# Layer 1's relative scores: copied out of PSUM by ScalarE, added by GpSimd, one unit further ahead

## The chip, the cores and the metric

One core of a Trainium2 chip runs the whole program, a four-layer decoder, in one launch. The metric is the device time of that launch in microseconds; less is better.

## The reference

Twelve residual blocks follow each other: three in each of four layers. The change touches `softmax_attention`, which three of them use: layer 0's self attention, layer 1's cross attention and layer 2's cross attention. Only layer 1's has relative scores:

```python
def _L1_xattn_ref(query, key, value, attention_mask, Wq, bq, Wk, bk, Wv, bv, rel_table):
    ...
    q = _split_heads(query @ Wq + bq, b)
    k = _split_heads(key @ Wk + bk, b)
    v = _split_heads(value @ Wv + bv, b)
    scores = jnp.einsum('bhqd,bhkd->bhqk', q, k)
    ...
    rel_k = rel_table[dist]
    scores = scores + jnp.einsum('bhqd,qkd->bhqk', q, rel_k)
    scores = scores / jnp.sqrt(jnp.asarray(HEAD_DIM, scores.dtype))
    scores = scores + attention_mask
    probs = jax.nn.softmax(scores, axis=-1)
    ctx = jnp.einsum('bhqk,bhkd->bhqd', probs, v)
```

64 sequences of 64 tokens, 128 features, 16 heads of 8, all in float32.

## The kernel before

The residual stream, the normalised stream and the weights stay in SBUF. Each block is a stage of its own with a barrier around it; inside a stage each engine has its own program, written out by hand, and waits on semaphores. Nothing reorders the instructions: what stands first in an engine's program runs first.

`softmax_attention` works on *units*. A unit is two sequences: 128 rows (64 queries of two sequences) by 16 heads x 64 keys, so a tile of 128x1024 float32. Four units make a group of 512 tokens. Layers 0 and 1 have one source of keys and values, so a *phase* is one group (8 phases, 32 units); layer 2 has two sources (16 phases, 64 units). `step(it, m, j, u)` is what an engine does around unit `m`, the `u`-th (0 to 3) of phase `j`; `turns` writes the steps of the first phase out, then loops, then writes the last ones out.

For one unit:

- TensorE, `scores_mm`: 8 products into PSUM banks 2 to 5. There is one such buffer, so the next unit's scores wait for the semaphore `s_read`.
- VectorE, `centre`: in layer 1 it first adds the relative scores (tile `l1x_rel`, loaded by SP's DMA queue, two buffers) to the scores in PSUM and writes `l1x_probs` (L566), which frees the scores; then the maximum over the keys (L570) and its subtraction (L572). In layers 0 and 2 there is no add, and maximum and subtraction read the scores from PSUM.
- ScalarE, `exp`: the exponential in place (L495).
- VectorE, `total`: the sum (L578) and its reciprocal (L580).
- GpSimd, `normalise`: multiplies by the reciprocal in place (L316).
- TensorE, `turn`: 8 transposes into banks 6 and 7 (L365); ScalarE, `evacuate`, copies them to SBUF (L499); TensorE, `values`: the products with the values (L387).
- VectorE, `context` and `residual`: once a group.

Each group also needs its queries, keys and values: a product on TensorE (`query` L394, `key` L398, `value` L403, the last in two halves), ScalarE's move of the result into a spread layout (L469, L489), and a copy of the value source by GpSimd (`stage`, L309). Bank 0 serves all of these in turn, one of them in each of the four slots `u`.

The engines run ahead of each other by fixed distances. In step `m` TensorE does the scores of unit `m + 4`, VectorE the sum of `m + 2` and the centring of `m + 4`, ScalarE the exponential of `m + 3`, GpSimd the multiplication of `m + 2`:

```python
def step(it, m, j, u):
    if more(it, m + 2):
        normalise(it, m + 2)
    if u in (0, 2) and more_phases(it, j + 1):
        pool.wait_ge(v_mm, count(phase(it, j) * 2 + (u // 2 + 1)))
        stage(it, j + 1, u // 2)
```

## Time and profile before

| what | us |
|---|---|
| median of 3 runs | 2818.95 (2815.3 to 2821.3) |
| the profiled execution's own time | 2811.04 |
| its span, from the first to the last instruction | 2809.3 |
| VectorE busy in the span | 1717.1 |
| GpSimd busy in the span | 405.2 |

The times of the rows below count from the span's start. Durations come from one profiled execution. Layer 0's attention lies at about 35 to 198 us, layer 1's cross attention at 643 to 828, layer 2's at 1320 to 1603.

### The profile page before, as it was taken

The page shows a single profiled execution, that of the slowest core. Times are in us where ns is not written, and L with a number is a line of the kernel's source. Part 1 is how long each engine was busy: PE and PEld are TensorE (multiplying, and loading weights), DVE is VectorE, ACT ScalarE, POOL GpSimd, SP SyncE. Part 2 cuts the span into 40 slices and gives each one's busy share as a digit, 9 for nine tenths or more (in the row PEclk, how much of TensorE's full clock was granted, in tenths as well). Part 3 has the DMA queues.
Part 4 walks back from the last instruction along what each step waited for, and adds up shares of the span by engine and source line. Part 5 has one row for each costly group of instructions (what it writes and reads, how often), then busy time and mean ns, then how long its engine had stood idle before and what let it go on. Part 6 is the DMA issues. An engine that isn't in the chain of part 4 may idle for free. (4 is left out here: it accounts for less than half of the span.)

```text
span 2809.3 us, 43578 instructions
## 1 busy us (share of the span) xinstructions
PE 2336.1 (83%) x14882; PEld 1239.3 (44%) x14882; DVE 1717.1 (61%) x2188; ACT 1094.0 (39%) x1811; POOL 405.2 (14%) x342
## 2 busy tenths in 40 slices
PE   6987977795667879996788879999877866899999
PEld 3654334333443334443666544444344344444444
DVE  4976158766973487354999735555556167645555
ACT  4764453304552433344677622222432432322222
POOL 1430020012430000000455400000000020400000
PEclk7999989897997989797999979999977977899999
DMA  4000000074321200000000011111100000033332
GB/s 178 1 2 4 0 0 1 1 225 114 105 54 53 69 0 0 0 0 0 2 2 2 2 30 51 49 51 50 62 0 0 0 1 0 0 104 106 105 107 91
DMA packets 49819, 113.95 MB, mean 41 GB/s; under 512 B 6624, under 2 KB 6624, under 8 KB 48992
## 3 DMA queue, kind: packets, MB, share of 16 engines
q1 hardware_dynamic: 49696, 112.24, 12.9%
q8 instruction: 86, 1.41, 0.2%
q14 instruction: 37, 0.30, 0.0%
HBM read 92.81 MB, written 19.40 MB: 40 GB/s over the span
## 5 line engine op out<-in xcount | busy, mean ns | idle before, releaser
L833 PE MATMUL banks<-h_normed,weights_experts 128*128 (+1 forms) x512 | 264.3, 598 | 10.1 <-PEq L55 10.1
L836 PE MATMUL banks<-h_normed,weights_experts 128*128 (+1 forms) x512 | 263.2, 596 | 0.0
L913 DVE TENSOR_TENSOR l2f_multiplied<-l2f_activated,banks 128x512 f32<-128x512 f32 x128 | 87.9, 687 | 148.7 <-PE banks L836 148.7
L913 DVE TENSOR_TENSOR l3f_multiplied<-l3f_activated,banks 128x512 f32<-128x512 f32 x128 | 87.9, 686 | 146.7 <-PE banks L836 146.7
L869 ACT ACTIVATE l3f_activated<-banks 128x512 f32<-128x512 f32 x128 | 76.4, 597 | 258.9 <-PE banks L833 258.9
L869 ACT ACTIVATE l2f_activated<-banks 128x512 f32<-128x512 f32 x128 | 76.4, 597 | 258.9 <-PE banks L833 258.9
L127 PE MATMUL banks<-x_residual,weights_first 128*128 128x512 f32 (+1 forms) x192 | 120.4, 740 | 49.8 <-PEq L55 49.8
L833 PEld LDWEIGHTS banks<-h_normed,weights_experts 128*128 128x128 f32 x512 | 98.1, 192 | 133.2 <-issue 133.2
L836 PEld LDWEIGHTS banks<-h_normed,weights_experts 128*128 128x128 f32 x512 | 97.9, 191 | 124.0 <-issue 124.0
L316 POOL TENSOR_TENSOR l2x_probs<-l2x_probs,l2x_small 128x1024 f32<-128x1024 f32 x64 | 121.8, 1904 | 135.1 <-DVE l2x_small L580 135.1
L842 PE MATMUL banks<-l3f_hidden,weights_experts 128*128 128x512 f32 x256 | 131.5, 595 | 5.4 <-DVE l3f_hidden L920 5.4
L842 PE MATMUL banks<-l2f_hidden,weights_experts 128*128 128x512 f32 x256 | 131.5, 595 | 5.4 <-DVE l2f_hidden L920 5.4
L175 DVE TENSOR_TENSOR h_normed<-x_residual,banks (+1 forms) x96 | 65.6, 684 | 78.9 <-PE banks L127 78.6
L181 DVE TENSOR_TENSOR h_normed<-h_normed,banks (+1 forms) x96 | 66.1, 688 | 67.1 <-ACT banks L160 67.1
L1577 PE MATMUL banks<-l2a_xn,l2e_diagonals 128*128 128x512 f32 (+3 forms) x240 | 100.1, 581 | 7.3 <-ACT l2e_diagonals L1562 7.3
L920 DVE TENSOR_TENSOR l3f_hidden<-l3f_multiplied,l3f_gates_spread 128x512 f32<-128x512 f32 x128 | 88.6, 692 | 7.4
L127 PEld LDWEIGHTS banks<-x_residual,weights_first 128*128 128x128 f32 x192 | 43.8, 235 | 110.1 <-issue 110.1
L920 DVE TENSOR_TENSOR l2f_hidden<-l2f_multiplied,l2f_gates_spread 128x512 f32<-128x512 f32 x128 | 88.6, 692 | 6.0
L157 ACT ACTIVATE banks<-banks,weights_first (+1 forms) x128 | 83.7, 654 | 17.4 <-PE banks L132 17.4
L1622 DVE SCALAR_TENSOR_TENSOR banks<-l2a_xn,l2e_kernel,banks 128x3008 f32<-128x3008 f32 (+46 forms) x47 | 85.7, 1823 | 1.7
L354 PE MATMUL banks<-l2x_keys_spread,l2x_queries_spread 32*128 32x128 f32 x1024 | 48.6, 306 | 43.0 <-DVE l2x_probs L572 36.3
L570 DVE TENSOR_REDUCE l2x_small<-banks 128x16 f32<-128x1024 f32 x64 | 75.2, 1175 | 14.5 <-PE banks L354 14.5
(458 smaller groups left out, 4821.3 us busy)
## 6 DMA issues: line engine op xcount, KB each, us to landing
l3f_gates_spread<-l3f_gate_rows SPq DMA_DIRECT2D x128, 256.0 KB, 3.5
relative_scores<-l1r_rows SPq DMA_DIRECT2D x64, 256.0 KB, 3.9
l1x_rel<-relative_scores SPq DMA_DIRECT2D x64, 256.0 KB, 3.8
l2f_gates_spread<-l2f_gate_rows SPq DMA_DIRECT2D x64, 256.0 KB, 3.4
l1f_gates_spread<-l1f_gate_rows SPq DMA_DIRECT2D x64, 128.0 KB, 3.0
weights_shared<-packed_shared SPq DMA_DIRECT2D x1, 4255.0 KB, 22.9
weights_experts<-packed_l3f SPq DMA_DIRECT2D x1, 3472.0 KB, 11.2
weights_experts<-packed_l2f SPq DMA_DIRECT2D x1, 3076.0 KB, 29.6
```

Source lines behind the costliest of these rows:

```text
L127: nc.tensor.matmul(k.ps[:, c], mean_w, src[:, c]).then_inc(mean_ready, 1)
L157: nc.scalar.activation(v, v, ACT.Ln, bias=eps).then_inc(logged, 1)
L316: nc.gpsimd.tensor_tensor(p, p, small[:, 2, m % 4].unsqueeze(2).broadcast_to([128, H, S]), ALU.mult).then_inc(p_ready, 1)
L570: nc.vector.tensor_reduce(mx, raw, AX.X, ALU.max).then_inc(max_ready, 1)
L833: m = nc.tensor.matmul(k.bank(i % 2), w1, hg)
L836: nc.tensor.matmul(k.bank(2 + i % 2), w3, hg).then_inc(rest_mm, 1)
L842: m = nc.tensor.matmul(k.bank(6), chunks[i][3], final(chunks[i])[:, i % 2], start=(i == 0), stop=(i == n - 1 and tail is None))
L869: ins = nc.scalar.activation(a[:, i % 2], k.bank(i % 2), func)
L913: nc.vector.tensor_tensor(m1[:, i % 2], a[:, i % 2], k.bank(2 + i % 2), ALU.mult)\
L920: nc.vector.tensor_tensor(m2[:, i % 2], (m1 if w3 is not None else a)[:, i % 2], spread[:, sel % RING], ALU.mult).then_inc(hidden, 1)
L1577: m = nc.tensor.matmul(k.ps[:, first:(g + 1) * GW], diag[:, j % DIAGS], xn[:, first - j * S:(g + 1) * GW - j * S], start=(j == 0), stop=(j ...
L1622: m = nc.vector.scalar_tensor_tensor(o, src, kern[:, j:j + 1], o, ALU.mult, ALU.add)
```

## The change

For layer 1 alone (`rel is not None`): a new tile `raw` (two buffers of 128x1024 in SBUF). ScalarE copies the scores from PSUM into it (`take`), which now frees the scores. GpSimd adds the relative scores to it in place, in two halves of 128x512 (`relative`), and raises a new semaphore `added`. VectorE's `centre` waits for that and takes maximum and subtraction from `raw`; its own add is gone. Its subtraction also waits until the turn four units back has read the buffer of `probs` that it writes. SP loads the next relative scores after `added`. TensorE's scores, ScalarE's copy and GpSimd's add run 5 units ahead instead of 4.

For all three stages: the slots of query, key and value products move. Key: slot 1 to 0. Query: 2 to 1. Value, first half: 3 to 2. Value, second half: slot 0 of its own group to slot 3 of the group before. GpSimd's copies of the value source go from slots 0 and 2 to 0 and 1. The first instructions of each stage are reordered alike.

```diff
+    AHEAD = 5 if rel is not None else 4
...
+            raw = st.sb(tag + "_raw_scores", [128, 2, H, S])
...
-                            sp.wait_ge(s_read, count(i * 2 + (p + 1)))
+                            sp.wait_ge(added, count(i * 2 + (p + 1)))
...
+                def relative(it, m):
+                    pool.wait_ge(rel_loaded[m % 2], count(it * (16 * NU) + 32 * (m // 2 + 1)))
+                    pool.wait_ge(s_read, count(unit(it, m) + 1))
+                    of_unit = raw[:, m % 2].rearrange("p (r b h) s -> p r b (h s)", r=NQ, b=2)
+                    for b in range(2):
+                        x = nc.gpsimd.tensor_tensor(of_unit[:, :, b], of_unit[:, :, b],
+                                                    relb[:, m % 2, b].rearrange("p (r c) -> p r c", r=NQ), ALU.add)
+                    x.then_inc(added, 1)
...
                 def step(it, m, j, u):
                     if more(it, m + 2):
                         normalise(it, m + 2)
-                    if u in (0, 2) and more_phases(it, j + 1):
-                        pool.wait_ge(v_mm, count(phase(it, j) * 2 + (u // 2 + 1)))
-                        stage(it, j + 1, u // 2)
+                    if rel is not None and more(it, m + AHEAD):
+                        relative(it, m + AHEAD)
+                    if u < 2 and more_phases(it, j + 1):
+                        pool.wait_ge(v_mm, count(phase(it, j) * 2 + (u + 1)))
+                        stage(it, j + 1, u)
...
+                def take(it, m):
+                    act.wait_ge(s_mm, count(unit(it, m) + 1))
+                    if isinstance(it, int) and unit(it, m) < 2:
+                        pass
+                    else:
+                        act.wait_ge(centred, count(unit(it, m) - 1))
+                    nc.scalar.copy(raw[:, m % 2].rearrange("p (r h) s -> p r (h s)", r=NQ), scores).then_inc(s_read, 1)
...
                     if more(it, m + 3):
                         exp(it, m + 3)
+                    if rel is not None and more(it, m + AHEAD):
+                        take(it, m + AHEAD)
                     if more(it, m + 1):
                         evacuate(it, m + 1)
...
-                    raw = by_head(scores)
-                    dve.wait_ge(s_mm, count(n + 1))
                     if rel is not None:
-                        dve.wait_ge(rel_loaded[m % 2], count(it * (16 * NU) + 32 * (m // 2 + 1)))
-                        extra = relb[:, m % 2].rearrange("p b (r c) -> p r b c", r=NQ)
-                        nc.vector.tensor_tensor(prob[:, m % 4].rearrange("p (r b h) s -> p r b (h s)", r=NQ, b=2),
-                                                by_seq(scores), extra, ALU.add).then_inc(s_read, 1)
-                        dve.wait_ge(s_read, count(n + 1))
-                        raw = out
-                    nc.vector.tensor_reduce(mx, raw, AX.X, ALU.max).then_inc(max_ready, 1)
+                        given = raw[:, m % 2].rearrange("p (r h) s -> p r h s", r=NQ)
+                        dve.wait_ge(added, count(n + 1))
+                        if not isinstance(it, int) or n >= 4:
+                            dve.wait_ge(t_mm, count(n - 3))
+                    else:
+                        given = by_head(scores)
+                        dve.wait_ge(s_mm, count(n + 1))
+                    nc.vector.tensor_reduce(mx, given, AX.X, ALU.max).then_inc(max_ready, 1)
                     dve.wait_ge(max_ready, count(n + 1))
-                    nc.vector.tensor_tensor(out, raw, mx.unsqueeze(3).broadcast_to([128, NQ, NQ, S]), ALU.subtract)\
+                    nc.vector.tensor_tensor(out, given, mx.unsqueeze(3).broadcast_to([128, NQ, NQ, S]), ALU.subtract)\
                         .then_inc(centred if rel is not None else s_read, 1)
```

GpSimd's program at the beginning of layer 1's cross attention, before: the copies of the value source around the clearing of the value tile, then the multiplications.

```order
L309 COPY l1x_source_twice<-ctx_features 128x512
L323 MEMSET l1x_values_spread 128x2048
L309 COPY l1x_source_twice<-ctx_features 128x512
L316 TENSOR_TENSOR l1x_probs<-l1x_probs,l1x_small 128x1024 x3
L309 COPY l1x_source_twice<-ctx_features 128x512
L316 TENSOR_TENSOR l1x_probs<-l1x_probs,l1x_small 128x1024 x2
```

The same place after the change, where L319 is the multiplication and L327 the add:

```order
L312 COPY l1x_source_twice<-ctx_features 128x512
L335 MEMSET l1x_values_spread 128x2048
L312 COPY l1x_source_twice<-ctx_features 128x512
L327 TENSOR_TENSOR l1x_raw_scores<-l1x_raw_scores,l1x_rel 128x4x128 x4
L319 TENSOR_TENSOR l1x_probs<-l1x_probs,l1x_small 128x1024
L327 TENSOR_TENSOR l1x_raw_scores<-l1x_raw_scores,l1x_rel 128x4x128 x6
L319 TENSOR_TENSOR l1x_probs<-l1x_probs,l1x_small 128x1024 x2
L327 TENSOR_TENSOR l1x_raw_scores<-l1x_raw_scores,l1x_rel 128x4x128 x2
L312 COPY l1x_source_twice<-ctx_features 128x512
```

Two adds a unit are new: those of units 0 and 1 stand ahead of the first multiplication, those of units 2 to 4 ahead of the second; from then on each multiplication has one unit's adds behind it.

VectorE's program in the same stage, before: add, maximum and subtraction of one unit, sum and reciprocal of another, and so on.

```order
L566 TENSOR_TENSOR l1x_probs<-banks,l1x_rel 128x1024
L570 TENSOR_REDUCE l1x_small<-l1x_probs 128x16
L572 TENSOR_TENSOR l1x_probs<-l1x_probs,l1x_small 128x1024
L578 TENSOR_REDUCE l1x_small<-l1x_probs 128x16
L580 RECIPROCAL l1x_small<-l1x_small 128x16
```

After the change (L612 maximum, L614 subtraction, L620 sum, L622 reciprocal):

```order
L612 TENSOR_REDUCE l1x_small<-l1x_raw_scores 128x16
L614 TENSOR_TENSOR l1x_probs<-l1x_raw_scores,l1x_small 128x1024
L620 TENSOR_REDUCE l1x_small<-l1x_probs 128x16
L622 RECIPROCAL l1x_small<-l1x_small 128x16
L612 TENSOR_REDUCE l1x_small<-l1x_raw_scores 128x16
```

The add is gone, and maximum and subtraction read the new SBUF tile.

TensorE's program at the beginning of this stage, before (L354 scores, L365 turn, L394 query, L398 key, L403 value):

```order
L354 MATMUL banks<-l1x_keys_spread,l1x_queries_spread 128x128 x8
L403 MATMUL banks<-weights_shared,l1x_source_twice 128x128 x4
L398 MATMUL banks<-ctx_features,weights_shared 128x512
L354 MATMUL banks<-l1x_keys_spread,l1x_queries_spread 128x128 x8
L394 MATMUL banks<-h_normed,weights_shared 128x512
L354 MATMUL banks<-l1x_keys_spread,l1x_queries_spread 128x128 x8
L365 MATMUL banks<-weights_first,l1x_probs 128x128 x8
L354 MATMUL banks<-l1x_keys_spread,l1x_queries_spread 128x128 x16
```

And after (L374 scores, L385 turn, L414 query, L418 key, L423 value):

```order
L374 MATMUL banks<-l1x_keys_spread,l1x_queries_spread 128x128 x8
L423 MATMUL banks<-weights_shared,l1x_source_twice 128x128 x4
L374 MATMUL banks<-l1x_keys_spread,l1x_queries_spread 128x128 x8
L423 MATMUL banks<-weights_shared,l1x_source_twice 128x128 x4
L374 MATMUL banks<-l1x_keys_spread,l1x_queries_spread 128x128 x8
L418 MATMUL banks<-ctx_features,weights_shared 128x512
L385 MATMUL banks<-weights_first,l1x_probs 128x128 x8
L374 MATMUL banks<-l1x_keys_spread,l1x_queries_spread 128x128 x8
```

Unit 1's scores stand ahead of the second key product now, the second value product comes early, and unit 3's scores stand behind the first turn as before. Layers 0 and 2 begin in the same new order.

## Rows read from the trace of the kernel before

**Rows 1.** Busy time by stretches: a group of four units in layer 1.

```profile
core 0: us, PE busy (x) PEld busy (x) DVE busy (x) ACT busy (x) POOL busy (x), PEclk, DMA share, GB/s
715.00:736.00 21.00, 14.10 (x247) 10.29 (x246) 20.59 (x22) 12.37 (x21) 8.72 (x6) 1.00 0.38 101
```

**Rows 2.** Timeline of one unit in layer 1, all engines.

```profile
start us, us, engine line op out<-in xcount [idle before <-releaser]
...
720.25 1.22 DVE L566 TENSOR_TENSOR l1x_probs<-banks,l1x_rel 128x1024 f32<-128x1024 f32 x1
720.41 1.91 POOL L316 TENSOR_TENSOR l1x_probs<-l1x_probs,l1x_small 128x1024 f32<-128x1024 f32 x1 [2.63 <-DVE l1x_small L580]
...
721.51 1.22 DVE L570 TENSOR_REDUCE l1x_small<-l1x_probs 128x16 f32<-128x1024 f32 x1
...
722.76 1.23 DVE L572 TENSOR_TENSOR l1x_probs<-l1x_probs,l1x_small 128x1024 f32<-128x1024 f32 x1
...
723.90 1.21 DVE L578 TENSOR_REDUCE l1x_small<-l1x_probs 128x16 f32<-128x1024 f32 x1
...
724.99 0.99 ACT L499 COPY l1x_probs_turned<-banks 128x1024 f32<-128x1024 f32 x1
...
725.34 1.23 DVE L566 TENSOR_TENSOR l1x_probs<-banks,l1x_rel 128x1024 f32<-128x1024 f32 x1
```

**Rows 3.** Timeline of VectorE: adds of units 3 and 31, and the stage's last residual.

```profile
668.35 1.23 DVE L566 TENSOR_TENSOR l1x_probs<-banks,l1x_rel 128x1024 f32<-128x1024 f32 x1 [0.29 <-PE banks L354]
...
813.92 1.16 DVE L566 TENSOR_TENSOR l1x_probs<-banks,l1x_rel 128x1024 f32<-128x1024 f32 x1
...
826.93 0.75 DVE L587 SCALAR_TENSOR_TENSOR x_residual<-banks,weights_shared,x_residual 128x512 f32<-128x512 f32 x1 [5.90 <-PE banks L387]
```

**Rows 4.** Timeline of GpSimd: unit 2's multiplication, the copy behind it, the last two.

```profile
673.58 1.90 POOL L316 TENSOR_TENSOR l1x_probs<-l1x_probs,l1x_small 128x1024 f32<-128x1024 f32 x1 [3.55 <-DVE l1x_small L580]
675.43 0.61 POOL L309 COPY l1x_source_twice<-ctx_features 128x512 f32<-128x512 f32 x1
...
819.75 3.76 POOL L316 TENSOR_TENSOR l1x_probs<-l1x_probs,l1x_small 128x1024 f32<-128x1024 f32 x2 [3.76 <-DVE l1x_small L580]
```

**Rows 5.** Groups of instructions on GpSimd: count, busy us, mean ns.

```profile
L316 POOL TENSOR_TENSOR l1x_probs<-l1x_probs,l1x_small 128x1024 f32<-128x1024 f32 x32 | 60.9, 1903 | 108.9 <-DVE l1x_small L580 108.9
L202 POOL TENSOR_TENSOR x_residual<-x_residual,h_normed x24 | 30.5, 1269 | 232.3 <-DVE h_normed L186 110.7 <-DVE h_normed L181 75.7 <-DVE l3a_normed L186 45.9
```

**Rows 6.** Timelines of GpSimd and VectorE in layer 3's router, all tiles in SBUF.

```profile
2433.20 1.71 POOL L1038 TENSOR_TENSOR x_residual<-x_residual,l3f_route_shared_out 128x512 f32 x1
2434.88 1.71 POOL L1032 TENSOR_TENSOR l3f_route_shared_hidden<-l3f_route_shared_gate,l3f_route_shared_up 128x512 f32<-128x512 f32 x1
...
2452.64 1.26 POOL L1038 TENSOR_TENSOR x_residual<-x_residual,l3f_route_shared_out 128x512 f32 x1
2453.86 1.26 POOL L1032 TENSOR_TENSOR l3f_route_shared_hidden<-l3f_route_shared_gate,l3f_route_shared_up 128x512 f32<-128x512 f32 x1
...
2424.63 0.69 DVE L1108 TENSOR_TENSOR l3f_route_values<-l3f_route_values,l3f_route_group_chosen 128x512 f32<-128x512 f32 x1
...
2433.82 1.64 DVE L1080 TENSOR_TENSOR l3f_route_marks<-l3f_route_marks,weights_shared 128x512 f32<-128x512 f32 x1
```

**Rows 7.** Timeline in layer 2: GpSimd's multiplication and VectorE's subtraction from PSUM.

```profile
1438.31 1.90 POOL L316 TENSOR_TENSOR l2x_probs<-l2x_probs,l2x_small 128x1024 f32<-128x1024 f32 x1 [2.89 <-DVE l2x_small L580]
...
1439.34 1.23 DVE L572 TENSOR_TENSOR l2x_probs<-banks,l2x_small 128x1024 f32<-128x1024 f32 x1
```

**Rows 8.** Timeline of TensorE at layer 1's start: unit 0's scores, its turn.

```profile
650.33 1.24 PE L354 MATMUL banks<-l1x_keys_spread,l1x_queries_spread 32*128 32x128 f32 x16 [1.54 <-ACT l1x_keys_spread L469]
...
665.17 1.94 PE L365 MATMUL banks<-weights_first,l1x_probs 128*128 128x128 f32 x8 [5.20 <-POOL l1x_probs L316]
```

**Rows 9.** Timelines of VectorE at the starts of layers 0 and 2: unit 1's maximum.

```profile
51.25 1.23 DVE L570 TENSOR_REDUCE l0a_small<-banks 128x16 f32<-128x1024 f32 x1 [4.80 <-PE banks L354]
...
1334.71 1.23 DVE L570 TENSOR_REDUCE l2x_small<-banks 128x16 f32<-128x1024 f32 x1 [3.69 <-PE banks L354]
```

More of the change, by code:

```diff
@@ L324, in _ @@
                 stage(0, 0, 1)
+                if rel is not None:
+                    for m in range(2):
+                        relative(0, m)
                 normalise(0, 0)
+                if rel is not None:
+                    for m in range(2, AHEAD):
+                        relative(0, m)
                 normalise(0, 1)
@@ L418, in _ @@
                 value(0, 0, 0)
+                scores_mm(0, 1)
                 pe.wait_ge(v_sb, count(1))
+                value(0, 0, 1)
+                scores_mm(0, 2)
+                pe.wait_ge(v_sb, count(2))
                 key(0, 1)
-                scores_mm(0, 1)
+                turn(0, 0)
+                scores_mm(0, 3)
                 if ns == 1:
@@ L424, in _ @@
                     query(0, 1)
-                scores_mm(0, 2)
-                turn(0, 0)
-                scores_mm(0, 3)
+                if rel is not None:
+                    scores_mm(0, 4)
                 def step(it, m, j, u):
-                    if more(it, m + 4):
-                        scores_mm(it, m + 4)
+                    if more(it, m + AHEAD):
+                        scores_mm(it, m + AHEAD)
                     if u == 0 and j % ns == 0 and out_w is not None and not first(it, j):
@@ L436, in step @@
                     values(it, m)
-                    if u == 0:
+                    if u == 0 and more_phases(it, j + 2):
                         if first(it, j):
@@ L440, in step @@
                         else:
-                            pe.wait_ge(v_sb, count(phase(it, j) * 2 + 1))
-                        value(it, j, 1)
-                    if u == 1 and more_phases(it, j + 2):
-                        pe.wait_ge(v_sb, count(phase(it, j) * 2 + 2))
+                            pe.wait_ge(v_sb, count(phase(it, j) * 2 + 2))
                         key(it, j + 2)
-                    if u == 2 and more_phases(it, j + 2) and (j + 2) % ns == 0:
+                    if u == 1 and more_phases(it, j + 2) and (j + 2) % ns == 0:
                         pe.wait_ge(k_sb, count(phase(it, j + 2) + 1))
                         query(it, j + 2)
-                    if u == 3 and more_phases(it, j + 1):
+                    if u == 2 and more_phases(it, j + 1):
                         if not more_phases(it, j + 2):
@@ L456, in step @@
                         value(it, j + 1, 0)
+                    if u == 3 and more_phases(it, j + 1):
+                        pe.wait_ge(v_sb, count(phase(it, j) * 2 + 3))
+                        value(it, j + 1, 1)
                 turns(pe, step)
@@ L512, in _ @@
                 act.wait_ge(zeroed, count(1))
+                if rel is not None:
+                    take(0, 0)
                 value(0, 0, 0)
+                if rel is not None:
+                    take(0, 1)
+                value(0, 0, 1)
+                if rel is not None:
+                    take(0, 2)
+                exp(0, 0)
                 key(0, 1)
-                exp(0, 0)
+                exp(0, 1)
+                if rel is not None:
+                    take(0, 3)
+                evacuate(0, 0)
                 if ns == 1:
                     query(0, 1)
-                exp(0, 1)
                 exp(0, 2)
-                evacuate(0, 0)
+                if rel is not None:
+                    take(0, 4)
                 def step(it, m, j, u):
@@ L524, in step @@
                         exp(it, m + 3)
+                    if rel is not None and more(it, m + AHEAD):
+                        take(it, m + AHEAD)
                     if more(it, m + 1):
                         evacuate(it, m + 1)
-                    if u == 0:
-                        value(it, j, 1)
-                    if u == 1 and more_phases(it, j + 2):
+                    if u == 0 and more_phases(it, j + 2):
                         key(it, j + 2)
-                    if u == 2 and more_phases(it, j + 2) and (j + 2) % ns == 0:
+                    if u == 1 and more_phases(it, j + 2) and (j + 2) % ns == 0:
                         query(it, j + 2)
-                    if u == 3 and more_phases(it, j + 1):
-                        value(it, j + 1, 0)
+                    if u > 1 and more_phases(it, j + 1):
+                        value(it, j + 1, u - 2)
                 turns(act, step)
```

4 lines of the change are left out of this document (2 added, 2 removed).

## The prediction

> **What bounds the kernel now.** I read the busy time by stretches first, because the kernel is a chain of stages with different limits and only the stages that call `softmax_attention` are touched. In layer 1's cross attention a group of four units lasts 21.0 us, and VectorE is busy for 20.59 of them, ScalarE for 12.37, GpSimd for 8.72 [rows 1]. So this stage runs at VectorE's pace and the other engines wait. The timeline shows what one unit costs VectorE: relative add at 720.25, maximum at 721.51, subtraction at 722.76, sum and reciprocal from 723.90, the next add at 725.34 [rows 2]. That is 1.26 + 1.25 + 1.14 + 1.44 = 5.09 us. With 0.75 us of residual in every fourth unit the 28 units from 668.35 to 813.92 take 145.57 us, 5.20 each [rows 3]. GpSimd's only steady work is the multiplication by the reciprocal, 1.90 us a unit [rows 2, 5], and half a copy of the value source, 0.61 us [rows 4].
>
> **What the change takes and adds.** VectorE loses the add: 1.26 of 5.09 us, 3.83 left. If VectorE stayed the bound this would be worth some 35 us. ScalarE gains one copy of 128x1024 out of PSUM a unit; its nearest row is the copy of the turned probabilities, the same size from PSUM, 0.99 us [rows 2]. It goes from 12.37/4 = 3.1 to 4.1 us a unit, below any pitch that comes out below, so I cost it at nothing but the start; at a pitch under 4.1 it would show. The relative rows' loads are released by GpSimd's add instead of VectorE's, and have two units' time before they are needed, as now: nothing.
>
> GpSimd gains two adds of 128x512 a unit, both operands full. The trace has that operation elsewhere: 1.27 us on average in the layer norms [rows 5], 1.26 us in layer 3's router when nothing disturbs it [rows 6]. From below there is half of the multiplication, 1.90/2 = 0.95, whose second operand is one value repeated 64 times [rows 5]. The layer norm's row is the same operation with the same kind of operands, so I take 1.26. Instructions that follow each other on GpSimd overlap a little: 2452.64 to 2453.86 is 1.22 from start to start [rows 6], two multiplications take 3.76, so 1.86 for the second, and the value copy ends 0.56 after the multiplication ahead of it [rows 4]. GpSimd alone: 1.86 + 2 x 1.22 + 0.56/2 = 4.58 us a unit. It becomes the bound, and by this alone the unit would be 0.6 us shorter.
>
> **What decides it: VectorE's subtraction against GpSimd.** After the change the subtraction reads scores and maximum both from SBUF, while GpSimd is never idle. Layer 3's router shows what then happens [rows 6]. VectorE's multiplication of two SBUF tiles (128x512) takes 0.69 us alone. At 2433.82 it takes 1.64: it ends at 2435.46, 0.55 after GpSimd's add ended at 2434.91. GpSimd's next multiplication, issued at 2434.88, takes 1.71 instead of 1.26 and ends at 2436.59, 1.13 after VectorE's end. So the two take turns, and of each only the first 0.13 to 0.14 us overlaps. A reduction, with one SBUF input, isn't touched: the maximum at 721.51 runs its 1.22 us inside GpSimd's 720.41 to 722.32 [rows 2]. Nor is the same subtraction in layer 2, where the scores come from PSUM: 1.23 us at 1439.34, with GpSimd busy until 1440.21 [rows 7]. In layer 1 the subtraction reads two SBUF tiles already, but starts 0.44 after GpSimd is done [rows 2], so the page of before shows no price.
>
> The subtraction (1.23) will thus hold GpSimd for 1.23 - 0.14 = 1.09 us, in every unit: the maximum can only start when the adds are done, so the subtraction comes up 1.25 us later, and by then GpSimd is inside the multiplication (1.86) that stands behind the adds. That multiplication is ready: sum and reciprocal, and in every fourth unit the residual, take 1.44 + 0.75 = 2.2 us, within the next adds' 2.35. The unit is then a ring through GpSimd: multiplication 1.86, subtraction 1.09, first add 1.13, second add 1.22, half a value copy 0.28: **5.58 us against 5.20**. The residual is hidden in it.
>
> The Trainium skill ("SBUF — State Buffer", section "SBUF: two separate sides") says that the shared port pair is an exclusive lock between GpSimd and a VectorE op with two SBUF inputs, held for the whole instruction. The trace agrees that they exclude each other, but not on the whole instruction: 0.55 of 0.69 and 1.13 of 1.26 [rows 6]. By the page whole durations would add up, which is one of the rivals below.
>
> **The sum.** Start: unit 0's scores are there at 651.57 [rows 8]. Copy 1.0 and two adds 2.5 give 655.1; maximum and subtraction of unit 0, then of unit 1, whose adds take turns with them, end at 662.2; sum and reciprocal 1.44, multiplication 1.90: 665.6. Only then, by GpSimd's order, come the adds of units 2, 3 and 4, and the next multiplication behind them. Unit 3's scores stand on TensorE behind the turn of unit 0 (1.94 us [rows 8]); with copies and subtractions in between I put unit 2's multiplication at 680, give or take 3, where it now starts at 673.58 [rows 4]. From there to the end of unit 31's adds are 27 rings: 680 + 27 x 5.58 = 830.7. Then three multiplications are left with VectorE's work between them: 1.86 + 1.09 + residual 0.75 + 1.44 until the next can start, 3.76 for the last two; and 4.17 from there to the residual's end, as now (823.51 to 827.68 [rows 3, 4]). That is 13.1: the stage ends at 843.8 instead of 827.68, +16.1.
>
> Layers 0 and 2 keep their operations; only slots move. VectorE is their bound too, and the moved value product (slot 0 to slot 3) trades places with one key product. What changes is the start: VectorE waits 4.80 us for unit 1's scores in layer 0 and 3.69 in layer 2 [rows 9], and these now stand ahead of the second key product. The wait shrinks, but the first multiplication still waits for the first exponential, now behind one more value copy. Bounds are 0 and 4; I take 0.8 each, -1.6.
>
> Together +14.5 on the profiled execution's 2811.04, so 2825.5. That execution lies 7.9 us below the median of the runs shown, so I add to the median: **2833 us**.
>
> **The rivals.**
> 1. *The two don't meet (faster).* If the subtraction held GpSimd for nothing, the ring is 4.58 and the start about 1.5 earlier: 678.5 + 27 x 4.58 + 12.0 (13.1 less the hold) = 814.2, -13.5 - 1.6, so 2804. Layer 2's subtraction speaks for it, which runs beside GpSimd untouched [rows 7]; the router's rows speak against, since their operands lie as these will [rows 6]. It decides where the hold is below about half a us: (827.68 + 1.6 - 13.1 - 680)/27 = 5.04 is the ring that breaks even.
> 2. *The adds cost 0.95 each.* Ring 5.58 - 0.62 = 4.96: 678.5 + 133.9 + 13.1 = 825.5, -2.2 - 1.6: 2815, no change that shows. For it speaks only the row of the multiplication [rows 5].
> 3. *Whole durations add up.* 1.90 + 1.23 + 2 x 1.26 + 0.31 = 5.96: 680 + 160.9 + 13.1 = 854, +26.3 - 1.6: 2844. Rows 6 speak against it by their 0.13 a turn. This is the rule of the page named above.
> 4. *GpSimd keeps the port over both adds.* Then the subtraction and the sum behind it stand in series with GpSimd, over 7 us a unit, +45 us. The router's VectorE got its turn at the first end although GpSimd's next had been issued [rows 6].
>
> **How the numbers follow.** I give the ring of 5.58 a chance of 0.57, rival 1 0.21, rival 2 0.11, rival 3 0.09, rival 4 0.02. A measurement of this kernel can tell about 0.2%, 5.6 us, from no change. Slower holds the first case nearly whole, rivals 3 and 4: 0.67; the same holds rival 2 and a sliver of the first: 0.12; faster 0.21. The likeliest case by itself spans 2824 (start as early as now, the value copies hidden) to 2846 (rival 3's adding up with the start's 3 us). The range reaches down to rival 1, since less than that would leave out more than 2 in 10: 2803 to 2846.
>
> **What would show it.** Right: in layer 1's cross attention GpSimd is busy for nine tenths or more, with adds of 1.26 and, right behind the subtraction, of more, about 1.7; the subtraction reads well over 1.23 (about 1.7, from issue to end); a group of four takes some 22.3 us; VectorE idles or waits in it. Wrong: the subtraction stays at 1.23 and the group falls under 20 us (rival 1); adds at 0.95 (rival 2); groups of 24 us (rival 3). If GpSimd itself stands idle, waiting for ScalarE's copies or for VectorE's reciprocals, my ring is not the one that binds.

## The result and the profile after

| | median us | all runs, us | runs |
|---|---|---|---|
| before | 2816.94 | 2812.57 to 2824.16 | 15 |
| after | 2826.43 | 2821.92 to 2831.69 | 15 |

The ratio after to before is 1.0033, with a 95% interval of 1.0024 to 1.0042: slower by 9.5 us. The profiled execution of the changed kernel took 2827.03 us with a span of 2825.3; that of before, 2811.04, lies below every one of the 15 timed runs here, so a comparison of the two profiles shows more than the medians do. VectorE is busy for 1701.6 us, GpSimd for 511.5.

A group of four units in layer 1's cross attention, in the windows view of the changed kernel (columns as in [rows 1]):

```profile
706.64:728.98 22.34, 15.41 (x244) 11.52 (x244) 18.78 (x18) 15.99 (x26) 22.34 (x15) 0.92 0.35 96
```

GpSimd is busy for all of the 22.34 us; VectorE, which filled its 21 us before [rows 1], is not (18.78). The unit is a ring through GpSimd now, 5.585 us long against 5.2. The timeline of GpSimd and VectorE shows its pieces (compare [rows 2]):

```profile
702.19 1.56 DVE L614 TENSOR_TENSOR l1x_probs<-l1x_raw_scores,l1x_small 128x1024 f32<-128x1024 f32 x1
...
706.24 1.22 DVE L612 TENSOR_REDUCE l1x_small<-l1x_raw_scores 128x16 f32<-128x1024 f32 x1 [1.07 <-POOL l1x_raw_scores L327]
706.64 1.89 POOL L319 TENSOR_TENSOR l1x_probs<-l1x_probs,l1x_small 128x1024 f32<-128x1024 f32 x1
707.49 2.12 DVE L614 TENSOR_TENSOR l1x_probs<-l1x_raw_scores,l1x_small 128x1024 f32<-128x1024 f32 x1
708.50 3.49 POOL L327 TENSOR_TENSOR l1x_raw_scores<-l1x_raw_scores,l1x_rel 128x512 f32<-128x512 f32 x2
709.54 1.21 DVE L620 TENSOR_REDUCE l1x_small<-l1x_probs 128x16 f32<-128x1024 f32 x1
710.78 0.25 DVE L622 RECIPROCAL l1x_small<-l1x_small 128x16 f32<-128x16 f32 x1
711.92 0.62 POOL L312 COPY l1x_source_twice<-ctx_features 128x512 f32 x1
712.49 1.91 POOL L319 TENSOR_TENSOR l1x_probs<-l1x_probs,l1x_small 128x1024 f32<-128x1024 f32 x1
```

The subtraction is issued at 707.49, while the multiplication runs, and reads 2.12 us; it ends at 709.61, 1.08 after the multiplication. Behind a value copy, as here, the subtraction comes early in the multiplication and waits longer; without a copy it reads 1.56 to 1.68, as at 702.19. GpSimd's two adds take 3.49 instead of 2.49 (2.49 is what the first pair of the stage takes, at 651.93 below, when VectorE has nothing to do yet), and the reciprocal at 710.78 finds the next multiplication held up behind them until 712.49. So 1.00 us of every unit goes to the subtraction's turn. Over the stage, in groups of instructions (count, busy us, mean ns of one, idle time ahead):

```profile
L327 POOL TENSOR_TENSOR l1x_raw_scores<-l1x_raw_scores,l1x_rel 128x512 f32<-128x512 f32 x64 | 107.7, 1703 | 11.3 <-ACT l1x_raw_scores L523 11.3
L614 DVE TENSOR_TENSOR l1x_probs<-l1x_raw_scores,l1x_small 128x1024 f32<-128x1024 f32 x32 | 59.1, 1846 | 1.1
```

An add takes 1703 ns on average where the same operation in the layer norms took 1269 [rows 5], and the subtraction 1846 ns against 1.23 us [rows 2]. The start and the end of the stage, on GpSimd and VectorE (compare [rows 3, 4]):

```profile
651.93 2.49 POOL L327 TENSOR_TENSOR l1x_raw_scores<-l1x_raw_scores,l1x_rel 128x512 f32<-128x512 f32 x2 [6.90 <-ACT l1x_raw_scores L523]
...
676.57 4.74 POOL L319 TENSOR_TENSOR l1x_probs<-l1x_probs,l1x_small 128x1024 f32<-128x1024 f32 x2
678.43 2.88 POOL L319 TENSOR_TENSOR l1x_probs<-l1x_probs,l1x_small 128x1024 f32<-128x1024 f32 x1
...
684.29 1.89 POOL L319 TENSOR_TENSOR l1x_probs<-l1x_probs,l1x_small 128x1024 f32<-128x1024 f32 x1
...
826.11 3.48 POOL L327 TENSOR_TENSOR l1x_raw_scores<-l1x_raw_scores,l1x_rel 128x512 f32<-128x512 f32 x2
...
834.69 3.76 POOL L319 TENSOR_TENSOR l1x_probs<-l1x_probs,l1x_small 128x1024 f32<-128x1024 f32 x2 [3.24 <-DVE l1x_small L622]
...
841.87 0.75 DVE L629 SCALAR_TENSOR_TENSOR x_residual<-banks,weights_shared,x_residual 128x512 f32<-128x512 f32 x1 [5.90 <-PE banks L407]
```

The pair of multiplications at 676.57 is units 1 and 2; the line at 678.43 shows unit 2's by itself, which is held by a subtraction; the line at 684.29 is unit 3, and 834.69 units 30 and 31. From unit 3 to unit 30 are 150.40 us, 5.570 a unit. The stage lasts from its first copy at 642.12 to 842.62, 200.5 us, against 184.6 before (643.05 to 827.68). Of these 15.9 us, 6.6 arise before unit 3's multiplication (42.2 us into the stage instead of 35.6), and 9.3 are 27 units at 5.570 instead of 5.227.

At the start of layer 0 VectorE's wait for unit 1's scores fell from 4.80 [rows 9] to 2.33, and a wait for the first exponential is new:

```profile
48.73 1.22 DVE L612 TENSOR_REDUCE l0a_small<-banks 128x16 f32<-128x1024 f32 x1 [2.33 <-PE banks L374]
...
52.68 1.22 DVE L620 TENSOR_REDUCE l0a_small<-l0a_probs 128x16 f32<-128x1024 f32 x1 [1.46 <-ACT l0a_probs L527]
```

### The profile page after: what moved, and what is told of

It is laid out like the page before. It is cut to its first block and busy times, and to the rows that moved or that the text cites. A ratio compares the mean times of both kernels' runs of the same rounds, so it can differ in the third digit from the quotient of the medians.

```text
span 2825.3 us, 43732 instructions
## 1 busy us (share of the span) xinstructions
PE 2350.3 (83%) x14882; PEld 1253.7 (44%) x14882; DVE 1701.6 (60%) x2156; ACT 1124.0 (40%) x1843; POOL 511.5 (18%) x406
## 3 DMA queue, kind: packets, MB, share of 16 engines
q1 hardware_dynamic: 49696, 112.24, 12.7%
## 5 line engine op out<-in xcount | busy, mean ns | idle before, releaser
L319 POOL TENSOR_TENSOR l2x_probs<-l2x_probs,l2x_small 128x1024 f32<-128x1024 f32 x64 | 121.8, 1904 | 136.9 <-DVE l2x_small L622 136.9
L327 POOL TENSOR_TENSOR l1x_raw_scores<-l1x_raw_scores,l1x_rel 128x512 f32<-128x512 f32 x64 | 107.7, 1703 | 11.3 <-ACT l1x_raw_scores L523 11.3
L374 PE MATMUL banks<-l2x_keys_spread,l2x_queries_spread 32*128 32x128 f32 x1024 | 49.6, 311 | 42.0 <-DVE l2x_probs L614 34.4
```

The costliest lines, as they stand in the source:

```text
L319: nc.gpsimd.tensor_tensor(p, p, small[:, 2, m % 4].unsqueeze(2).broadcast_to([128, H, S]), ALU.mult).then_inc(p_ready, 1)
L327: x = nc.gpsimd.tensor_tensor(of_unit[:, :, b], of_unit[:, :, b], relb[:, m % 2, b].rearrange("p (r c) -> p r c", r=NQ), ALU.add)
```

## The experiments

Theory: the subtraction, with both inputs in SBUF, and GpSimd's instructions take turns, so that each unit pays for the subtraction on GpSimd's side as well. Rivals: GpSimd's adds are slow by themselves; ScalarE's copies or the start carry the loss; or the loss is in the reordered slots. In the table a unit is the mean from unit 3's to unit 30's multiplication, and "start" the time from the stage's first copy to unit 3's multiplication; the stage is layer 1's cross attention. Ratios are to the runs of the kernel before on the same chip; they differ a little from the ratio of the medians that the text gives.

| kernel | ratio, 95% interval | start | unit | stage |
|---|---|---|---|---|
| before (shown) | | 35.6 | 5.227 | 184.6 |
| before, once more | 0.9994 (0.9981 to 1.0006) | 35.6 | 5.227 | 185.9 |
| after (shown) | 1.0033 (1.0024 to 1.0042) | 42.2 | 5.570 | 200.5 |
| slots alone | 0.9991 (0.9980 to 1.0002) | 33.7 | 5.227 | 184.5 |
| subtraction with one input | 0.9950 (0.9935 to 0.9965) | 39.3 | 4.770 | 176.0 |
| four ahead | 1.0332 (1.0310 to 1.0354) | 42.4 | 8.551 | 282.1 |
| after again | 1.0046 (1.0030 to 1.0062) | 42.1 | 5.570 | 201.3 |
| half an add each | 0.9982 (0.9966 to 0.9998) | 39.6 | 5.044 | 184.7 |
| the same, in turn | 0.9987 (0.9970 to 1.0003) | 39.9 | 4.924 | 181.8 |
| after, in turn | 1.0070 (1.0046 to 1.0094) | 42.1 | 5.854 | 209.3 |
| half each, new start | 0.9974 (0.9960 to 0.9988) | 37.6 | 4.924 | 179.4 |
| slots alone, again | 0.9988 (0.9975 to 1.0001) | 33.7 | 5.227 | 184.5 |

**The kernel before, once more.** No edit.

> The kernel before once more, unchanged, for a second profile of it. The prediction's sum gave +14.5 us; the two profiled executions differ by 16.0, the medians by 9.5. Theory A (the profiled execution of before was a fast one, and the change itself costs about 10): this profile lies some 4 to 8 us above 2811, and the extra time is spread over stages that the change doesn't touch, while layer 1's cross attention again takes 184.6 us. Theory B (the stage itself varies from run to run): the extra time lies in that stage. Timed against itself: ratio 1.000.

Measured: 2815.57 us against 2818.08, ratio 0.9994 (0.9981 to 1.0006). Its profiled execution spans 2816.2, 6.9 more than the one shown. Layer 1's cross attention takes 185.9 us, 1.2 more, all of it in the wait of its last residual (7.14 instead of 5.90); layer 2's takes 288.4 instead of 282.6, and that is 5.8 of the 6.9. So neither theory holds as written: the extra time is in one stage, which the change touches in its slots. The windows view there, and at the same places of the execution shown first:

```profile
1407.00:1428.00 21.00, 17.99 (x338) 13.15 (x336) 20.66 (x23) 15.35 (x24) 12.03 (x9) 1.00 0.01 2
1428.00:1449.00 21.00, 15.57 (x244) 12.47 (x245) 15.89 (x19) 11.59 (x19) 8.89 (x7) 0.84 0.02 4
...
1491.00:1512.00 21.00, 16.51 (x260) 12.75 (x260) 16.42 (x19) 12.68 (x21) 8.71 (x6) 0.84 0.02 3
```

```profile
1424.00:1445.00 21.00, 16.91 (x303) 13.38 (x301) 18.83 (x22) 13.81 (x24) 10.63 (x7) 0.92 0.01 3
1487.00:1508.00 21.00, 16.36 (x318) 12.39 (x317) 19.55 (x22) 14.98 (x24) 11.46 (x9) 1.00 0.01 2
```

In two stretches of the repeat the granted clock is 0.84, so TensorE was at the lower of its two levels (1.2 GHz instead of 2.4) for about a third of them; it had been busy for 17.99 of 21 us just before the first. VectorE, which this stage waits for, is busy for 15.89 and 16.42 us there instead of 20.66: it waits for scores. In the execution shown first the clock reads 0.92 and 1.00 and VectorE is busy for 18.83 and 19.55, which is 6.1 us more in the two stretches together. So that execution isn't typical by some 6 us, for a reason that has nothing to do with the change.

**The slots alone.** Layer 1 keeps VectorE's add and four units' lead; only the slots and the stages' beginnings are those of the change.

```diff
-    AHEAD = 5 if rel is not None else 4
+    AHEAD = 4
...
-                    if rel is not None and more(it, m + AHEAD):
-                        relative(it, m + AHEAD)
```

> Only the reordered slots and the new first instructions of the three attention stages; layer 1's add stays on VectorE, four units ahead. Theory (as predicted): VectorE remains the bound in all three stages, only the starts get shorter, layers 0 and 2 by about 1 to 2 us each, layer 1 by 1 to 2: 2 to 5 us faster than before, a group of four in layer 1 still 21.0 us. Rival (the slots matter in the steady state too, by freeing TensorE's bank 0 earlier): groups of four shorter than 21.0 us in layer 1 or than 17.3 in layer 0, and over 6 us faster.

Measured: 2814.48 against 2818.08, 0.9991; and in a second set of runs, in which "the kernel above" is the last one of this section (half each, a new start):

> The reordered slots alone once more, VectorE adding all relative scores as before, beside the runs of the kernel above. Theory: the slots save some 2 to 4 us at the stages' starts and nothing else, ratio 0.9985 to 0.9993, and the kernel above is 4 us or more below this one. Rival: the slots are worth as much as the split add, then both come out within 2 us of each other.

Measured there: 2814.88 against 2817.58, 0.9988. Each interval just includes 1; both medians lie about 3 us below before. Layer 1's ring is unchanged at 5.227; its start is 1.9 us earlier, and its last residual waits 7.65 us instead of 5.90 (7.14 in the second execution of before), so its length stays. Layer 0's attention takes 161.3 and 161.6 us against 163.4 in both executions of before. The loss is not in the slots; that they gain the 3 us is likely, but not clear of the scatter.

**A subtraction with one input.** The subtraction is replaced by a second maximum over the same tile, which reads only one tile of SBUF, and the exponential reads the raw scores: the subtraction of the maximum is left out. With it two waits move from the subtraction to the exponential (for a free buffer of `raw` and for the turn four units back), and at the start ScalarE's first exponential stands ahead of its third copy.

```diff
-                    nc.vector.tensor_tensor(out, given, mx.unsqueeze(3).broadcast_to([128, NQ, NQ, S]), ALU.subtract)\
-                        .then_inc(centred if rel is not None else s_read, 1)
+                    if rel is not None:
+                        nc.vector.tensor_reduce(mx, given, AX.X, ALU.max).then_inc(centred, 1)
```

> The changed kernel, but VectorE's subtraction in layer 1 is replaced by a second maximum over the same tile, which takes as long (1.22 us) and has one SBUF input; the exponential reads the raw scores. It leaves out the subtraction of the maximum. Theory (GpSimd and a VectorE operation with two SBUF inputs exclude each other): nothing holds GpSimd, its adds read 1.26 in every unit, the ring is 1.86 + 2 x 1.22 + 0.28 = 4.58, a group of four 18.3 us instead of 22.3, and the kernel some 27 us faster than the changed one, some 15 faster than before. Rival (GpSimd's own work and its waits for ScalarE and VectorE set the pace): group of four stays above 21 us.

Measured: 2804.85 us against 2818.08, 0.9950: 13 us below before, and some 23 below the changed kernel by the two ratios, where 15 and 27 were expected. In groups of instructions:

```profile
L327 POOL TENSOR_TENSOR l1x_raw_scores<-l1x_raw_scores,l1x_rel 128x512 f32<-128x512 f32 x64 | 80.5, 1281 | 13.3 <-ACT l1x_raw_scores L523 13.3
...
L616 DVE TENSOR_REDUCE l1x_small<-l1x_raw_scores 128x16 f32<-128x1024 f32 x32 | 39.0, 1220 | 1.1
```

The adds are back at 1281 ns, with ScalarE's copies as in the change, and an operation of the same tile and the same place on VectorE takes 1220. Adds slow by themselves fall. The second maximum differs from the subtraction in two ways: it has one input less, and it writes 128x16 instead of 128x1024. Rows of before tell the two apart: VectorE's add with one operand in PSUM writes a full tile beside GpSimd's multiplication and neither is longer (1.22 at 720.25, 1.91 at 720.41 [rows 2]), and so does layer 2's subtraction [rows 7]. So the second input from SBUF is what the two fight over. The unit is 4.770, somewhat above 4.58: the 27 units include a wait of 1.95 us for ScalarE's copy at the start, one of 2.80 for the reciprocal at the end, and six of 0.33 for the reciprocal behind the residual.

**Four units ahead.** Everything as in the change, but scores, copy and add run four units ahead.

```diff
-    AHEAD = 5 if rel is not None else 4
+    AHEAD = 4
```

> The changed kernel with scores, copy and adds four units ahead as before, not five. Theory: the adds of a unit then stand right in front of its own maximum and subtraction, and GpSimd's next multiplication waits for the sum behind them, so GpSimd idles through maximum 1.25, subtraction 1.23 and sum with reciprocal 1.44: ring 1.86 + 2.44 + 0.15 + 3.9 = 8.3 us, a group of four about 33.5, the kernel 75 us slower than the changed one; the subtraction meets no GpSimd instruction and reads 1.23, the adds 1.26. Rival (five or four units ahead makes no difference, since GpSimd is busy all the time): group of four near 22.3 us.

Measured: 2912.48 us, 1.0332, some 84 us above the changed kernel by the two ratios, where 75 were expected. GpSimd and VectorE, one unit:

```profile
719.50 1.90 POOL L319 TENSOR_TENSOR l1x_probs<-l1x_probs,l1x_small 128x1024 f32<-128x1024 f32 x1 [3.54 <-DVE l1x_small L618]
721.36 2.50 POOL L327 TENSOR_TENSOR l1x_raw_scores<-l1x_raw_scores,l1x_rel 128x512 f32<-128x512 f32 x2
723.99 1.22 DVE L608 TENSOR_REDUCE l1x_small<-l1x_raw_scores 128x16 f32<-128x1024 f32 x1 [4.56 <-POOL l1x_raw_scores L327]
725.24 1.23 DVE L610 TENSOR_TENSOR l1x_probs<-l1x_raw_scores,l1x_small 128x1024 f32<-128x1024 f32 x1
```

With one unit less of lead the two engines work one after the other: reciprocal, multiplication, adds, maximum, subtraction, sum. Nothing overlaps, so nothing is held, pair and subtraction read 2.50 and 1.23, and the unit is 8.55, somewhat more than expected. The fifth unit of lead is not a refinement of the change: without it the loss is ten times as large.

**The changed kernel, once more.** No edit.

> The changed kernel once more, beside the same runs of the kernel before as the next three. The two profiled executions shown differ by 16.0 us, the medians by 9.5. Theory A: the ring through GpSimd is fixed, the difference lies in the execution of before that was shown (its repeat spans 2816.2, with 288.4 us instead of 282.6 in layer 2's attention, where the granted clock falls to 0.84 in two stretches); then layer 1's stage takes 200 to 201 us again, a group 22.3, and the ratio is 1.003 to 1.005. Rival: layer 1's stage itself varies between executions by several us; then it is found at 195 or less here.

Measured: 2825.45 against 2812.72, 1.0046. The unit is 5.570 as before, the stage 201.3: theory A. Layer 1's loss is the same in both executions, 200.5 and 201.3 against 184.6 and 185.9, some 15.6 us.

**Half an add each.** GpSimd adds the half of each unit that ScalarE has copied (two banks), VectorE adds the other half straight out of PSUM ahead of its maximum. The whole reference is computed.

```diff
+                    lower = raw[:, m % 2].rearrange("p (r b h) s -> p r b (h s)", r=NQ, b=2)[:, 0:2]
+                    nc.gpsimd.tensor_tensor(lower, lower, relb[:, m % 2].rearrange("p b (r c) -> p r b c", r=NQ)[:, 0:2],
+                                            ALU.add).then_inc(added, 1)
...
+                    nc.vector.tensor_tensor(raw[:, m % 2].rearrange("p (r b h) s -> p r b (h s)", r=NQ, b=2)[:, 2:4],
+                                            by_seq(scores)[:, 2:4],
+                                            relb[:, m % 2].rearrange("p b (r c) -> p r b c", r=NQ)[:, 2:4], ALU.add).then_inc(halved, 1)
...
                     if more(it, m + 2):
                         total(it, m + 2)
+                    if rel is not None and more(it, m + AHEAD):
+                        half(it, m + AHEAD)
```

> GpSimd adds half of each unit (one instruction of 128x512), VectorE the other half straight out of PSUM; the whole reference is computed. VectorE: sum and reciprocal 1.44, half add 0.66, maximum 1.25, subtraction 1.14, a quarter of the residual 0.19: 4.68 us a unit. GpSimd: 1.86 + 1.22 + 0.28 = 3.36, with the subtraction's hold of 1.09 4.45. Theory (taking turns): the subtraction comes up 1.91 after the reciprocal, just as the multiplication of 1.86 ends; if it gets the turn, a unit takes 4.7 to 4.9, a group 18.8 to 19.5, and the time is some 10 to 15 us below before; if GpSimd's add gets it, the subtraction reads about 2.3 and a unit takes 5.7, a group 22, as after the change. Rival (no exclusion, the adds are slow by themselves): the subtraction stays at 1.23, a group takes 18.7.

Measured: 2810.31 against 2812.72, 0.9982, far from the 10 to 15 us expected. Layer 1's stage is as long as before, 184.7: its 27 units are 4.9 us shorter together, its start is 4.0 and its end 1.1 longer, so what there is of a gain can't come from it. The unit is 5.044, between the two cases. The timeline shows both of them within some eleven us (L327 add on GpSimd, L627 subtraction, L313 copy of the value source, L607 VectorE's half add):

```profile
704.75 0.69 DVE L607 TENSOR_TENSOR l1x_raw_scores<-banks,l1x_rel 128x512 f32<-128x512 f32 x1
704.83 1.90 POOL L320 TENSOR_TENSOR l1x_probs<-l1x_probs,l1x_small 128x1024 f32<-128x1024 f32 x1 [1.03 <-DVE l1x_small L635]
...
706.60 1.23 DVE L627 TENSOR_TENSOR l1x_probs<-l1x_raw_scores,l1x_small 128x1024 f32<-128x1024 f32 x1
706.69 2.28 POOL L327 TENSOR_TENSOR l1x_raw_scores<-l1x_raw_scores,l1x_rel 128x512 f32<-128x512 f32 x1
...
715.81 1.27 POOL L327 TENSOR_TENSOR l1x_raw_scores<-l1x_raw_scores,l1x_rel 128x512 f32<-128x512 f32 x1
715.87 2.29 DVE L627 TENSOR_TENSOR l1x_probs<-l1x_raw_scores,l1x_small 128x1024 f32<-128x1024 f32 x1
```

At 706.60 the subtraction comes 0.09 us ahead of the add, takes its 1.23, and the add reads 2.28. At 715.81 the add comes 0.06 ahead, takes its 1.27, and the subtraction reads 2.29. Whoever is first has the turn, and the other loses a whole microsecond.

**Half each, in a fixed turn.** GpSimd's add of unit m+5 also waits until the subtraction of unit m+4 is done.

```diff
+                    if in_turn:
+                        pool.wait_ge(centred, count(unit(it, m)))
                     pool.wait_ge(rel_loaded[m % 2], count(it * (16 * NU) + 32 * (m // 2 + 1)))
```

> As the kernel with half an add on each engine, but GpSimd's add of unit m+5 waits on a semaphore until the subtraction of unit m+4 is done, so the order in which the two use SBUF is fixed. Theory (taking turns): multiplication 1.86, subtraction 1.14, add 1.22 and half a copy 0.28 stand in series at 4.5 to 4.7 with the semaphores' latency, VectorE needs 4.68: a unit takes 4.7 to 4.9, a group 18.8 to 19.5, the subtraction reads at most 1.4, the add 1.26; the stage ends some 9 us before that of the kernel before, the kernel some 11 us below it, 2806, ratio 0.995 to 0.998. Rival (the hold is not exclusion, the subtraction is lengthened by something else, such as ScalarE's copies): the subtraction still reads 1.6 or more, a group takes over 20.5.

Measured: 2810.37 against 2812.72, 0.9987. The stage is 181.8, 2.9 below the kernel with half each and no turn, where the medians show no difference. In groups of instructions:

```profile
L629 DVE TENSOR_TENSOR l1x_probs<-l1x_raw_scores,l1x_small 128x1024 f32<-128x1024 f32 x32 | 45.1, 1411 | 1.1
L329 POOL TENSOR_TENSOR l1x_raw_scores<-l1x_raw_scores,l1x_rel 128x512 f32<-128x512 f32 x32 | 40.9, 1279 | 49.6 <-DVE l1x_probs L629 35.2 <-ACT l1x_raw_scores L526 14.4
```

The adds read 1279 ns and the subtraction 1411, a little above the expected 1.4, since in some units it still waits for the multiplication's end; the group from 738.93 to 758.51 is 19.58, just above the 18.8 to 19.5 expected. The ring came out nearly as the theory has it, the gain did not: unit 3's multiplication starts 39.9 us into the stage instead of 35.6, which takes back 4.3 of the 8.2 that 27 shorter rings give, and the last residual waits 1.1 longer.

**The changed kernel, in a fixed turn.** The same wait in the changed kernel.

> The changed kernel with one wait more: GpSimd's adds of unit m+5 wait on a semaphore until the subtraction of unit m+4 is done. Theory (the two take turns anyway): the ring has the same pieces, 1.86 + 1.09 + 2.44 + 0.28, and the latency of one semaphore; a unit takes 5.6 to 5.8, the pair of adds falls from 3.5 to 2.5 with an idle time of about 1.1 ahead of it, and the time is 1 to 7 us above the changed kernel. Rival (the adds are lengthened by something else, such as ScalarE's copies or their own operands): they still take 3.5, the wait comes on top, and a unit takes 6.5 or more, 25 us or more above the changed kernel.

Measured: 2835.42, over four runs: above the changed kernel of the same set by 10.0 by the medians, by 7 by the two ratios, so at the upper end of what was expected or over it. In groups of instructions:

```profile
L329 POOL TENSOR_TENSOR l1x_raw_scores<-l1x_raw_scores,l1x_rel 128x512 f32<-128x512 f32 x64 | 81.8, 1300 | 43.7 <-DVE l1x_probs L616 32.3 <-ACT l1x_raw_scores L525 11.5
...
L616 DVE TENSOR_TENSOR l1x_probs<-l1x_raw_scores,l1x_small 128x1024 f32<-128x1024 f32 x32 | 59.0, 1843 | 1.1
```

The adds fall from 1703 to 1300 ns, and 32.3 us of idle time, 1.24 in each of 26 units, stand ahead of them with the subtraction as their releaser. What read as long adds is a wait in disguise: written as a semaphore, it shows as idle time. The unit grows by 0.28, somewhat more than the 0 to 0.2 expected, since the adds now start 0.08 to 0.25 us after the subtraction's end, where the held add ends as if it had begun 0.1 before it.

**Half each, a new start.**

```diff
-                    for m in range(2):
+                    for m in range(3):
                         relative(0, m)
...
-                    for m in range(2, AHEAD):
-                        relative(0, m)
+                    relative(0, 3)
                 normalise(0, 1)
+                if rel is not None:
+                    relative(0, 4)
...
+                if rel is not None:
+                    scores_mm(0, 3)
                 turn(0, 0)
```

> The half-each kernel with the fixed turn, and its start reordered: GpSimd's first multiplications no longer stand behind the adds of units 3 and 4, and unit 3's scores stand ahead of the first turn on TensorE. In the kernel with the fixed turn unit 1's multiplication waits behind these adds until 671.52, though its reciprocal is there at 669.24; unit 3's multiplication starts 39.85 us after the stage's first copy, against 35.56 in the kernel before and 33.7 with the slots alone. Theory (what is left of the gain is lost at the start): unit 3's multiplication comes at 35 us or earlier, the ring stays at 4.9, the stage is 4 to 6 us shorter, 176 to 178, and the kernel some 7 to 10 us below before, ratio 0.9965 to 0.9975. Rival (the start is set by the chain from the first scores to the first exponentials): it comes at 38 or later and the stage stays at 180 or more.

Measured: 2810.85 against 2817.58, 0.9974 (0.9960 to 0.9988): faster than the kernel before, by 6.7 us, and the whole reference is computed. Half of what was expected of the start came: unit 3's multiplication is at 37.6, not 35, and the stage at 179.4, both between the theory and the rival. Unit 1's multiplication now starts at 667.00, 24.6 us into the stage instead of 32.2, but VectorE then waits 3.62 us for unit 4's scores. Against the slots alone, run beside it, it is 4.0 us less, so some 3 of the 6.7 us may be the slots'.

## Why the prediction was right, point by point

**The bound moved to GpSimd, and the hold decides it.** The ring was put at 5.58 us; it is 5.585 in the group shown and 5.570 over 27 units, in both executions of the changed kernel (5.587 without the last of them, at the stage's end, where GpSimd waits 3.24 us for a reciprocal). The hold was put at 1.09; the subtraction ends 1.08 after the multiplication. In the sum it raises the ring by 1.00, from 4.58 to 5.58, since the first add is entered at 1.13 there, and the pair of adds takes 1.00 longer (3.49 against 2.49). That this is the cause is shown, not only argued: without the second input the adds return to 1281 ns and the kernel is faster than before; with the turn written out as a wait, the same microsecond shows as idle time. Rival 1 (no meeting) falls with the subtraction's 1846 ns and the group of 22.34 us, rival 2 (adds at 0.95) with the 1281 ns. Rival 3 would give groups of 24 us, rival 4 units of over 7. The Trainium skill ("SBUF — State Buffer", section "SBUF: two separate sides") says that whichever of the two starts first gets the shared pair. The trace agrees by the rows at 706.60 and 715.81, where 0.09 and 0.06 us decide. Its "for the whole instruction" is again a little too long here: at 715.87 the subtraction, 1.23 alone, ends 1.08 after the add that it waits for.

**Two signs that were mis-sized.** The adds right behind the subtraction were to read about 1.7. By the prediction's own pieces the first add of a pair reads 1.09 + 1.13 and a little overlap, about 2.26, and so it does (708.50 to 710.76); the 1703 ns are the mean over all adds, the second of each pair at 1.27 among them, and hit the 1.7 by chance. The subtraction was put at about 1.7 as well; in most units it reads 1.56 to 1.68 or, behind a value copy, 2.12 to 2.22, which the prediction did not tell apart.

**Layer 1's sum.** The stage begins 0.93 us earlier here than in the profile of before (642.12 against 643.05), so the times are compared from its first copy. Unit 2's multiplication was put at 36.95 (680), give or take 3, and starts at 36.31 (678.43). The adds of unit 31 were put to end at 187.6 (830.7) and end at 187.5 (829.59), 13.1 us were given to the rest and 13.0 were taken. The stage was put at 200.7 and lasts 200.5; it is 15.9 longer in the profile shown, 16.1 in the prediction. In part this is luck: for the 14.4 us from the first multiplication's end to unit 2's the prediction shows no working, only "give or take 3"; 14.0 were found, of which GpSimd waits 3.75 for ScalarE's copies.

**The cost at nothing.** ScalarE's copies do not bind the ring: it is busy for 15.99 of 22.34 us. They show at the start alone, with 11.3 us of GpSimd's waiting, 6.90 of it ahead of the first add. The loads of the relative rows end no wait in the group shown.

**What was mis-sized: the slots.** The term was -1.6 for layers 0 and 2 together. Layer 0's attention took 161.3 and 162.5 us in the changed kernel's two executions against 163.4, and the slots alone came out 3.6 and 2.7 us below before, with intervals that just include no change. In layer 2 the size can't be told from the profiles: its length is 279.6 and 285.4 in two executions of the changed kernel, 282.6 and 288.4 in two of before, and the clock's dips make as much difference as the slots.

**What was mis-sized: the base, and a rest.** The sum of +14.5 was added to the median shown, 2818.95, of three runs; the 15 runs of the result, these three among them, gave 2816.94. So the 2833 is 7 us above the measured 2826.43, 2.0 by the base and 5.0 by the difference, 14.5 against 9.5. The difference itself is 9.5 us in one set of runs and 12.7 in the other. Layer 1's +15.6 with the 3 us that the slots alone saved is +12.6: the second set agrees, the first is 3 us less. These 3 us are hardly clear of the scatter: the slots' saving is known only to lie between none and some 6 us, so the sum between 9.6 and 15.6, and the first set's interval is 6.8 to 11.8. If something stands behind them, it stays open; the clock's dips in layer 2, several us from one execution to the next, are a candidate that was not tried.

## What to carry to other kernels

Before work moves from VectorE to GpSimd, look which VectorE instructions will then run beside a GpSimd that is never idle: one with two inputs in SBUF takes its turn out of GpSimd's time. So GpSimd's own work in a unit plus that turn must stay below the unit as it is; here it was 4.58 + 1.00 against 5.2. VectorE's work with one operand in PSUM, or with one input, stood beside GpSimd for nothing here. That is why sharing the add half and half, VectorE's half straight out of PSUM, shortened the unit where moving the whole of it lengthened it, to 5.044 and with a fixed turn to 4.924. And look at the start of a stage when the lead grows: with half an add each in turn the start took back 4.3 of the 8.2 us that the shorter units gave, and a new order of the first adds and scores won 2.3 of them back. Only with that order was the kernel clearly faster than before.

## What the runs showed that was not expected

A GpSimd copy, which has one input, is held by VectorE's subtraction as its adds are: in the kernel with half an add each the copy of 128x512, 0.61 us in [rows 4], reads 1.61 here and ends 0.47 after the subtraction:

```profile
701.32 2.02 DVE L627 TENSOR_TENSOR l1x_probs<-l1x_raw_scores,l1x_small 128x1024 f32<-128x1024 f32 x1
702.19 1.61 POOL L313 COPY l1x_source_twice<-ctx_features 128x512 f32 x1
```

VectorE's half add with one operand in PSUM and one in SBUF isn't held: 0.69 us at 704.75, almost all of it beside the multiplication that runs from 704.83 to 706.73.

The time of layer 2's attention, which VectorE bounds, varies between 279.5 and 288.4 us over the twelve profiled executions, though its units do the same work in all of these kernels. It goes with the mean granted clock of the stage: with the new slots 279.5 and 279.6 us at 0.97, 280.5 and 282.4 at 0.96, 282.2 to 282.7 at 0.94, 285.3 and 285.4 at 0.93; with the old ones 282.6 at 0.95 and 288.4 at 0.93. In the repeat of the kernel before the loss lies in stretches with a granted clock of 0.84, in which VectorE waits for TensorE's scores.
